# Attention mask of the second pair of heads moved from TensorE to VectorE, the copy of transposes put ahead of the second maxima, and two banks for the leading query chunks

## What was changed

Four things are changed. The scores of the second pair of heads (`h = 1`) get no mask matmuls. Instead, VectorE adds the mask to those two banks in place, ahead of the row maxima of that pair: in two instructions (384 columns and 4 columns of two heads) in query tiles 0 to 2, in one of 2 x 256 columns a row in the others; the maxima wait for it on a new semaphore. In VectorE's order of a round, the copy of transposes of the unit before now comes ahead of the mask and the maxima of the second pair. Of the query chunks projected ahead of the first unit, numbers 1 and 3 go to bank 4 instead of bank 5, and a chunk waits only for the copy of the chunk that last used its bank.

```diff
--- before.py
+++ after.py
@@ -194,6 +194,9 @@
 
         return ap.rearrange("p (s w) -> p s w", s=3)[:, 0:3:2, :]
 
+    def mask_of(m, lo, hi):
+        return mkb[:, m, lo:hi].unsqueeze(1).to_broadcast([128, 2, hi - lo])
+
     nc.const_aps.register(F32, 1.0 / D, cst_sb[:, 0:1])
     nc.const_aps.register(F32, EPS, cst_sb[:, 1:2])
     nc.const_aps.register(F32, -1.0, cst_sb[:, 2:3])
@@ -223,6 +226,10 @@
 
     def q_chunk(c):
         return c // 16, (c // 4) % 4, c % 4
+
+
+    def q_bank(c):
+        return ph(4 if c in (1, 3) else 5)
 
     def q_set(s):
         return qb[(s + 1) % 3]
@@ -294,7 +301,8 @@
     wq_ld = [sem(f"wq_ld{i}") for i in range(5)]
     qp_done, q_done = sem("qp_done"), sem("q_done")
     wo_ld = [sem(f"wo_ld{i}") for i in range(4)]
-    sc_done, max_done, ex_done = sem("sc_done"), sem("max_done"), sem("ex_done")
+    sc_done, mask_done, max_done, ex_done = (sem("sc_done"), sem("mask_done"),
+                                             sem("max_done"), sem("ex_done"))
     den_done, rec_done, pr_done = sem("den_done"), sem("rec_done"), sem("pr_done")
     ptp_done, pt_dve, pt_act = sem("ptp_done"), sem("pt_dve"), sem("pt_act")
     pv_done, ao_done = sem("pv_done"), sem("ao_done")
@@ -471,10 +479,12 @@
             if part == 0:
                 if g == 0:
                     e.wait_ge(wq_ld[hd % 5], 16 * (hd // 5 + 1))
-                if c:
+                if c >= LEAD:
                     e.wait_ge(q_done, c)
+                elif c >= 2:
+                    e.wait_ge(q_done, c - 1)
             for dc in range(8 * part, 8 * part + 8):
-                ins = e.matmul(ph(5), lhsT=wqb[hd % 5][:, dc, :],
+                ins = e.matmul(q_bank(c), lhsT=wqb[hd % 5][:, dc, :],
                                rhs=xnT[:, dc, 512 * g:512 * g + 512],
                                start=(dc == 0), stop=(dc == DC - 1))
             if part:
@@ -508,6 +518,13 @@
                     e.wait_ge(ex_done, 4 * (u - 1) + j + 1)
                 q = q_set(u // 4)[:, j, 128 * (qi % 4):128 * (qi % 4) + 128]
                 window, sinks = score_cols(j)
+                if h:
+
+                    e.matmul(ph(j)[:, window], lhsT=q, rhs=keys(kv, 128 * qi, 384),
+                             start=True, stop=True)
+                    ins = e.matmul(ph(j)[:, sinks], lhsT=q, rhs=keys(kv, HALO + TOK, SINK),
+                                   start=True, stop=True)
+                    continue
 
 
                 e.matmul(ph(j)[:, window], lhsT=q, rhs=keys(kv, 128 * qi, 384),
@@ -716,6 +733,18 @@
 
         def row_max(u, h):
             e.wait_ge(sc_done, 2 * u + h + 1)
+            if h:
+                qi = u % NQI
+                if qi < 3:
+                    sc = pair(h, 0, [[516, 2], [1, 384]])
+                    e.tensor_add(sc, sc, mask_of(qi, 0, 384))
+                    sc = pair(h, 384, [[128, 2], [1, 4]])
+                    e.tensor_add(sc, sc, mask_of(qi, 384, SC_N)).then_inc(mask_done, 1)
+                else:
+                    sc = pair(h, 0, [[516, 2], [256, 2], [1, 128]])
+                    e.tensor_add(sc, sc, mask_of(3, 0, 384).rearrange(
+                        "p j (s w) -> p j s w", s=3)[:, :, 0:3:2, :]).then_inc(mask_done, 1)
+                e.wait_ge(mask_done, u + 1)
             e.reduce_max(s_max[u % 2][:, 2 * h:2 * h + 2], pair(h, 0, [[512, 2], [1, SC_N]]),
                          AX.X, negate=True).then_inc(max_done, 1)
 
@@ -740,8 +769,6 @@
                 normalise(p - 1, 1)
             if p + LEAD > 64:
                 add_o(p + LEAD - 65)
-            if p < UNITS:
-                row_max(p, 1)
             if p:
                 e.wait_ge(ptp_done, 2 * (p - 1) + 1)
                 if p >= 3:
@@ -749,6 +776,7 @@
                 e.tensor_copy(ptb[(p - 1) % 2][:, :, 0:2, :], ptv[:, :, 0:2, :]
                               ).then_inc(pt_dve, 1)
             if p < UNITS:
+                row_max(p, 1)
                 normalise(p, 0)
         for m in range(LEAD, 64):
             add_o(m)
@@ -826,7 +854,7 @@
             e.wait_ge(qp_done, c + 1)
             if c >= 12:
                 e.wait_ge(sc_done, 8 * (c // 4 - 2))
-            e.activation(q_set(c // 4)[:, c % 4, :], ph(5), AF.Copy,
+            e.activation(q_set(c // 4)[:, c % 4, :], q_bank(c), AF.Copy,
                          scale=QSCALE).then_inc(q_done, 1)
 
         def ao_out(u):
```

## What the kernel has to compute

```python
# x [4, 4096, 2048]; 16 heads of 128, 4 kv heads, WINDOW 256, SINK 4; FFN hidden 5632
def attn(x, wq, wk, wv, wo):
    q, k, v = heads(x @ wq.T), heads(x @ wk.T), heads(x @ wv.T)   # k, v: each shared by 4 heads
    scores = einsum('bhtd,bhsd->bhts', q, k) / sqrt(128)
    mask = (s <= t) & ((s < SINK) | (s >= t - WINDOW + 1))
    ms = where(mask, scores, finfo.min)
    ex = exp(ms - max(ms)) * mask
    attn = ex / maximum(sum(ex), 1e-9)
    return merge(attn @ v) @ wo.T

def ffn(x, gate_w, up_w, down_w, gate_s, up_s, down_s):
    hdn = silu((x @ gate_w.T) * gate_s) * ((x @ up_w.T) * up_s)
    return (hdn @ down_w.T) * down_s

x = x + attn(layernorm(x), ...)
x = x + ffn(layernorm(x), ...)
```

## Baseline

| | |
|---|---|
| time, median of 3 runs | 2677.96 us (2677.08 to 2762.01) |
| the profiled execution's own time | 2677.24 us |
| its span on the slowest core (core 5) | 2675.7 us |
| spans of the eight cores | 2671.1 to 2675.7 us |
| PE busy (matmuls) | 2627.4 us, 98% of the span |
| DVE (VectorE) busy | 648.9 us, 24% |
| ACT (ScalarE) busy | 536.9 us, 20% |
| PE share of the chain that ended last | 97% |
| PE, DVE, ACT busy in the 100 us from 400 to 500 us (attention units) | 100.0, 64.1, 68.1 us |
| granted TensorE clock there, as a share of full speed | 1.00 |

### Its profile

How to read it: one execution, slowest core, us unless ns; L and a number is a source line. 1 busy time by engine, 2 the same in 40 slices (tenths; PEclk the granted TensorE clock), 3 DMA queues, 4 the chain that set the end, 5 groups by cost and what they waited for, 6 DMA issues and landing times.

```text
span 2675.7 us, 35423 instructions; the slowest of 8 cores (2671.1 to 2675.7 us)
## 1 busy us (share of the span) xinstructions
PE 2627.4 (98%) x13776; PEld 1257.8 (47%) x13776; DVE 648.9 (24%) x1336; ACT 536.9 (20%) x1013; POOL 156.1 (6%) x297
## 2 busy tenths in 40 slices
PE   5999999999999999999999999999999999999999
PEld 2545555554444444444444444444444444444444
DVE  4516666664442111111110110121111111101111
ACT  3426666663222110011110000000001110100000
POOL 0000000000000000000000000000000000000000
PEclk8999999999999999999999999999999999999999
DMA  8601010227435944444445566664444444446661
GB/s 221 166 8 17 17 33 10 48 67 163 173 150 165 168 77 79 75 75 79 76 74 127 119 117 132 138 138 79 76 74 78 78 74 78 78 72 142 135 128 45
DMA packets 72938, 257.61 MB, mean 96 GB/s; under 512 B 8388, under 2 KB 8900, under 8 KB 66244
## 3 DMA queue, kind: packets, MB, share of 16 engines
q0 software_dynamic: 43584, 159.40, 35.5%
q1 hardware_dynamic: 29192, 95.94, 10.9%
HBM read 376.95 MB, written 37.75 MB: 155 GB/s over the span
## 4 chain that ended last, share of the span: by engine, by line
PE 97%; DMA 2%; DVE 0%; issue 0%; ACT 0%; POOL 0%; DVEq 0%; ACTq 0%; POOLq 0%
PE pb L617 23%; PE pb L629 23%; PE pb L657 23%; PE pb L477 8%; PE pb L492 8%; PE pb L434 2%; PE pb L448 2%; PE pb L546 2%; PE pb L535 2%; PE pb L513 1%; DMA wvt_sb<-wvt 1%; DMA wot<-wot 1%; PE pb L523 1%; PE pb L459 1%; PE pb L586 1%; PE pb L520 0%
## 5 line engine op out<-in xcount | busy, mean ns | idle before, releaser
L617 PE MATMUL pb<-xn2T,wr 128*128 128x512 bf16 x2816 | 622.1, 379 | 1.1 <-DVE x L699 1.1
L629 PE MATMUL pb<-xn2T,wr 128*128 128x512 bf16 x2816 | 622.1, 379 | 0.0
L617 PEld LDWEIGHTS pb<-xn2T,wr 128*128 128x128 bf16 x2816 | 275.4, 98 | 333.7 <-issue 1.5
L629 PEld LDWEIGHTS pb<-xn2T,wr 128*128 128x128 bf16 x2816 | 275.6, 98 | 331.9
L904 ACT ACTIVATE silu<-pb,gs_sb 128x512 f32<-128x512 f32 x176 | 120.9, 687 | 1385.8 <-PE pb L617 1385.8
L657 PE MATMUL pb<-wr,h_a 128*128 128x512 bf16 x1536 | 332.8, 379 | 2.0 <-DVE h_b L763 2.0
L657 PE MATMUL pb<-wr,h_b 128*128 128x512 bf16 x1280 | 277.6, 379 | 0.0
L477 PE MATMUL pb<-xnT,wqb 128*128 128x512 bf16 x1024 | 241.1, 379 | 3.4 <-ACT q L829 3.4
L657 PEld LDWEIGHTS pb<-wr,h_a 128*128 128x128 bf16 x1536 | 150.2, 98 | 183.7 <-issue 2.9
L492 PE MATMUL pb<-wot,ao 128*128 128x512 bf16 x1024 | 227.1, 381 | 5.3 <-DMA wot<-wot 5.3
L763 DVE SCALAR_TENSOR_TENSOR h_a<-pb,us_sb,silu 128x512 bf16<-128x512 f32 x96 | 72.1, 751 | 587.8 <-PE pb L629 587.8
(11 more groups left out here) (68 smaller groups left out, 1420.2 us busy)
## 6 DMA issues: line engine op xcount, KB each, us to landing
wr<-gt POOLq DMA_DIRECT2D x88, 512.0 KB, 5.1
wr<-ut POOLq DMA_DIRECT2D x88, 512.0 KB, 5.1
wr<-dnt POOLq DMA_DIRECT2D x88, 512.0 KB, 5.1
xb<-xo SPq DMA_DIRECT2D x16, 1024.0 KB, 11.1
x<-xo SPq DMA_DIRECT2D x16, 1024.0 KB, 5.0
x1spill<-x SPq DMA_DIRECT2D x16, 1024.0 KB, 5.0
x1r<-x1spill SPq DMA_DIRECT2D x64, 256.0 KB, 13.4
out<-osb SPq DMA_DIRECT2D x64, 256.0 KB, 9.0
```

What stands on the lines that cost most here:

```text
L617: ins = e.matmul(ph(4 * (i % 2) + grp), lhsT=wring[w % NSLOT][:, 128 * dc:128 * dc + 128], rhs=xn2T[grp][:, :, dc, :], start=(dc == 0), st ...
L629: ins = e.matmul(ph(4 * (i % 2) + 2 + grp), lhsT=wring[(w + 1) % NSLOT][:, 128 * dc:128 * dc + 128], rhs=xn2T[grp][:, :, dc, :], start=(dc ...
```

## Forecast, written ahead of the run

TensorE was taken to bound the attention stage, with ScalarE's chain equally long. Terms of 3.2 (banks) + 1.8 (wide masks) - 1 (last rounds) = 4 us, plus a chance of a softer ScalarE limit, led to 2672.5 us, range 2661 to 2679.

## Timing with the edit

The edit hardly moved the run time (-0.23%).

The changed kernel takes 2671.75 us (median; the kernel before took 2678.06 us beside it), a ratio of 0.9977 with a 95% interval of 0.9968 to 0.9985: faster by 6.3 us, or a quarter of a per cent. The profiled execution's span is 2669.2 us on its slowest core (core 2). Some executions of every kernel here are slower, with the cores of one die at a lower granted clock (0.85 to 0.92 in the changed kernel's, 0.99 to 1.00 otherwise); ratios and intervals leave them out, medians don't.

The account below looks back on a forecast made before the run.

Parts of the forecast that it names:

- the prices that the prediction read from the rows: TensorE's matmul times in the attention stage: 0.216 us for 512 columns, 0.108 us for a mask of 256 columns.
- TensorE's work falls by 15.6 us: Attention units: masks taken off TensorE save 11.2 us in 52 units and about 4.4 in 12; most won't show.
- ScalarE's chain is exactly as long as TensorE's work beside it, and isn't shortened: Each round: probabilities times values waits for ScalarE's copy of transposes, so with 0.22 us less work TensorE arrives earlier and waits.
- The surplus of rounds with wide masks, 1.8 us: In the 12 units with wide masks, about 0.15 us each of TensorE's removed work is won, 1.8 us together.
- The two banks take away most of 3.4 us of waits: Ahead of the units: TensorE no longer waits for most copies of leading query chunks; counted as 3.2 us of gain.
- VectorE's addition costs nothing in the steady rounds: Mask adds of 0.69 or 1.0 us delay maxima some 1.6 us, exponents perhaps 0.6, still before the next query copy.
- ScalarE's chain stretched by PSUM traffic: VectorE's extra PSUM accesses lengthen ScalarE's chain 0.15 us a round, 9 us in 59 rounds, giving about 2682 us.
- The last five rounds may lose 1 us: At the end of the stage, where VectorE also adds the output, its mask additions may cost 1 us together.
- the chance that ScalarE's limit is softer than read: Attention rounds: ScalarE's chain might hold TensorE less than read; were it no limit, the time would be about 2661 us.

## Afterwards

### Why the prediction was right

The forecast was 2672.5 us, by an argument that most of the removed work would not show; measured were 2671.75 us, 6.3 us faster than before (ratio 0.9977, 0.9968 to 0.9985).

**The main cause.** The gain has two parts. Over half of it is the second bank for the leading query chunks, which took away four waits of 0.84 us ahead of the units (with one bank again the kernel took 2675.18 us, 3.4 more). The rest comes from the 58 rounds from the first to the 59th unit, which gained 2.85 us (374.28 to 371.43), although TensorE had some 14 us less to do in them (48 narrow ones at 0.22 us and ten with wide masks at 0.37, an estimate from the prices that the prediction read from the rows).

Those rounds were bound twice. TensorE's own work took 6.40 us a round. A loop through ScalarE took 6.38: from the query copy over two exponents to the end of the copy of the transposes 2.63 us, then 0.25 us to the start of the product of probabilities and values on TensorE, then 3.50 us on TensorE (that product, the scores of the first pair, half a filler) to the next query copy. The scores of the second pair aren't in this loop. Moving their mask took 0.22 us a round off TensorE's work and nothing off the loop, so the round fell by 0.02 us only, and TensorE waited the other 0.20 us for ScalarE's copy. This is shown: with that copy put one exponent earlier the same kernel took 2662.34 us with rounds of 6.18 us, while the same move in the kernel before gave nothing (2678.28 against 2677.78 us), because there TensorE's work was the limit. Each of the two edits gives little or nothing in a narrow round by itself, and together they give the 0.22 us.

**TensorE's work falls by 15.6 us: in all, and most of it hidden.** Right as far as it can be read. The pair's score matmuls moved from 0.30 us apart to 0.20. By the prediction's prices some 14 us of it lie between the first and the 59th unit; once ScalarE's loop is shortened too, that stretch takes 361.40 us instead of 374.28, 12.9 us less.

**ScalarE's chain is exactly as long as TensorE's work beside it, and isn't shortened.** Right to 0.02 us a round. The chain on ScalarE took 2.63 us before and after. The sign of it in the profile before was the weight load of the product: it idled 0.28 us with "issue" as its releaser, and its matmul followed 0.05 us later, where loads that come in time stand about 0.2 us ahead of their matmul. The idle time grew to 0.50 us.

**The surplus of rounds with wide masks, 1.8 us, is all that shows of the moved mask.** Right for those rounds, but a little more showed. All 2.85 us are the mask's (with all masks back on TensorE the stretch took 374.26 us, as before). The three groups of three wide rounds and the one behind them took 26.53 to 26.58 us before and 25.99 to 26.07 after, 1.6 us less together; the first two rounds gave 0.4 us, the next four 0.3, and the forty others 0.6, at 0.01 to 0.02 us each.

**The two banks take away most of 3.4 us of waits.** Right: with one bank the trace showed four waits of 0.84 us again. The arrival at the first unit came 3.4 us earlier in the mean of the eight cores.

**VectorE's addition costs nothing in the steady rounds.** Right. The additions took 0.69 and 0.96 us (0.69 and 1.0 were taken), the maxima came 1.7 us later (1.6) and the exponents 0.86 us later (0.6), all within the slack. Without the additions the stretch took 371.40 us against 371.43. ScalarE's chain stretched by PSUM traffic, named as the strongest way to a slower kernel, didn't show: it took 2.63 us as before. The Trainium skill's page "VectorE: DVE Perf Modes" (section "The TRN2 errata") gives (N + 151)/0.96 ns for an fp32 addition of two tensors, 691 ns for 512 columns; by the same formula 768 columns are estimated at 957 ns. The 689 and 955 ns of the trace, with one operand and the result in PSUM, agree.

**The last five rounds may lose 1 us.** They lost 0.3 us in the mean of the eight cores. On core 5 three waits of 0.42 us for VectorE's copy went, and three for probabilities of 0.19, 0.18 and 0.81 us came.

**The sum, and some luck.** The terms were 3.2 + 1.8 - 1 = 4 us; the traces have 3.4, 3.0 and -0.3. The forecast stood at 5.5 us for the chance that ScalarE's limit is softer than read. It wasn't: its loop gave way by 0.02 us a round. What was missing came from a smaller loss in the last rounds and from rounds without wide masks, so that 5.5 lies nearer to the measured 6.3 than the argument can claim.

**VectorE's new order was a condition of the gain.** The forecast didn't price it. With the mask moved and the maxima left ahead of the copy of transposes, the narrow round was 6.53 us, the wide one 7.03, and the profiled execution took 2687.56 us, 8 us more than the kernel before: VectorE's copy then becomes the last thing that the product waits for.

### What to carry to other kernels

An engine that is busy without a gap can still stand level with a second chain. Before work is taken off it, look in the trace at the places where it consumes what others make. In this kernel a weight load that idled on "issue" and started 0.05 us ahead of its matmul, instead of 0.2 us, was the sign that the operand came at the last moment, and the work taken off turned into waiting until that operand came earlier too. Here 0.22 us a round could be had only by both edits at once. The time between an operand's producer and its consumer could be shortened by order alone (its copy ahead of work that has slack), without an instruction more on either engine. And a change in several parts is worth taking apart: here the small one, the second bank, gave more than the one that moved 15.6 us of work.

### What the runs showed of the hardware

- A gap can hide in a full busy share. In the changed kernel TensorE was 0.20 us late in nearly every narrow round, and yet counted as busy for 317.8 of 320 us (the stretch from 250 to 570 us of core 5, 50 rounds), since a matmul of 512 columns is recorded with 379 ns but hands over after 216. So only some 2 of 10 us of lateness show as idle time. The Trainium skill's page "Perfetto Trace Analysis" (section "Tensor Engine Instruction") says that a matmul's reported end is an estimate and not a measurement; the starts are what the lateness was read from here.
- An added wait on a semaphore that had long been reached seems to have a price on a chain. ScalarE's query copy has a second wait from the thirteenth chunk on. In the kernel before and in the changed one alike (core 5) it starts 0.48 us behind the start of the filler's last matmul up to the twelfth chunk, and 0.53 us from the thirteenth on. In the changed kernel the rounds ahead of that took 6.32 us and those behind it 6.38. No run took the wait away by itself, so this is read and not tested.
- The weight load of the product came 0.22 us behind the end of ScalarE's copy where that ended last, and 0.33 us behind the end of VectorE's where that ended last. The load waits for VectorE's semaphore first and for ScalarE's after it, so that the difference may be the order of the waits and not the engine; no run turned it round.
- The wait for the output weights ahead of the last rounds differed by core: the round with it took 11.2 to 14.3 us before and 11.3 to 14.2 us after, on different cores. So gains of a few microseconds are better judged from the rounds, or from the mean of the eight cores, than from the slowest core of one execution.
